# Edge sort: three wide products and one shared sum in place of sixteen fused products with running sums

## What was changed

Each round's eight ranks were eight instructions that compare, mask and sum (L388), and its eight look-ups were eight more (L370), with the two sums added afterwards. Now one wide comparison covers the eight columns, one wide product masks it with the earlier edges of the column, one wide product picks the looked-up places, the two products stand side by side in terms (128 + 125 elements per column), and one sum over both gives found. In the program's order the comparison and the mask of a round are now parted by the previous round's place.

```diff
-            same, picked = j.sb("same", [128, STREAMS, 128]), j.sb("picked", [128, STREAMS, 128])
-            rank, found, both = j.sb("rank", [128, 2, STREAMS]), j.sb("found", [128, 2, STREAMS]), j.sb("both", [128, 2, STREAMS])
+            same, terms = j.sb("same", [128, STREAMS, 128]), j.sb("terms", [128, STREAMS, 128 + NP])
+            found = j.sb("found", [128, STREAMS])
...
-                    def pick(i):
-                        n = i % 2
+                    def compare(i):
+                        at = slice(i * STREAMS, (i + 1) * STREAMS)
+                        dve.tensor_tensor(same[:, :, :], key_row[:, i % 3, :, :], key[:, at].unsqueeze(2).to_broadcast([128, STREAMS, 128]), ALU.is_equal).then_inc(ranked, 1)
+
+                    def rank(i):
+                        dve.drain()
+                        dve.tensor_tensor(terms[:, :, 0:128], same[:, :, :], const["before"][:, :].unsqueeze(1).to_broadcast([128, STREAMS, 128]), ALU.mult)
+
+                    def place(i):
+                        n, at = i % 2, slice(i * STREAMS, (i + 1) * STREAMS)
                         dve.wait_ge(looked, i + 1)
-                        for u in range(STREAMS):
-                            ins = dve.scalar_tensor_tensor(out=picked[:, u, 0:NP], in0=look_ps[n][:, u, 0:NP], scalar=1.0, in1=hot_l[:, n, u, :], op0=ALU.mult, op1=ALU.mult, accum_out=found[:, n, u:u + 1])
-                        ins.then_inc(picked_all, 1)
+                        dve.tensor_tensor(terms[:, :, 128:128 + NP], look_ps[n][:, :, 0:NP], hot_l[:, n, :, :], ALU.mult).then_inc(picked_all, 1)
                         dve.drain()
-                        dve.tensor_tensor(both[:, n, :], found[:, n, :], rank[:, n, :], ALU.add)
+                        dve.reduce_sum(found[:, :], terms[:, :, :], axis=AX.X)
                         dve.drain()
-                        at = slice(i * STREAMS, (i + 1) * STREAMS)
-                        dve.tensor_tensor(where[:, at], both[:, n, :], bad[:, at], ALU.add).then_inc(placed, 1)
+                        dve.tensor_tensor(where[:, at], found[:, :], bad[:, at], ALU.add).then_inc(placed, 1)
...
-                        for u in range(STREAMS):
-                            c = i * STREAMS + u
-                            ins = dve.scalar_tensor_tensor(out=same[:, u, :], in0=key_row[:, i % 3, u, :], scalar=key[:, c:c + 1], in1=const["before"][:, :], op0=ALU.is_equal, op1=ALU.mult, accum_out=rank[:, n, u:u + 1])
-                        ins.then_inc(ranked, 1)
+                        compare(i)
                         if i:
-                            pick(i - 1)
+                            place(i - 1)
+                        rank(i)
                         beside.vector(dve, i)
-                    pick(GROUPS - 1)
+                    place(GROUPS - 1)
```

## The program it belongs to

```
x, src, dst, edge_attr_2 = ...            # 100000 edges, 3125 nodes
agg = jax.ops.segment_sum(msg, dst, ...)  # in every graph layer
```

## Where the time went without the edit

| | |
|---|---|
| median of 3 runs | 11644.28 us (11637.09 to 11646.57) |
| profiled execution, its time and span | 11641.39 us, span 11639.7 us |
| VectorE (DVE) busy | 6039.6 us (52%) |
| GpSimd (POOL) busy | 6024.8 us (52%) |
| TensorE (PE) busy | 7436.9 us (64%) |
| scatters of the main list, L402 | 784, 814.2 us busy, mean 1038 ns |
| scatters of the gate's list, L402 | 512, 521.9 us busy, mean 1019 ns |

### Profiler output for the unedited kernel

How to read it: one execution, slowest core, us unless ns; L and a number is a source line. 1 busy time by engine, 2 the same in 40 slices (tenths; PEclk the granted TensorE clock), 3 DMA queues, 4 the chain that set the end, 5 groups by cost and what they waited for, 6 DMA issues and landing times. The chain is left out here.

```text
span 11639.7 us, 114013 instructions
## 1 busy us (share of the span) xinstructions
PE 7436.9 (64%) x32472; PEld 5901.8 (51%) x32472; DVE 6039.6 (52%) x17050; ACT 2348.4 (20%) x5596; POOL 6024.8 (52%) x6164
## 2 busy tenths in 40 slices
PE   3784185067775488836778476788629657776536
PEld 2553065055554378834666334566528545555424
DVE  6996287089986422232122235777631245554465
ACT  0331011011110155511122011144312111111001
POOL 0777557577773077715777405777510147775000
PEclk7665555578777777768899787888859877777767
DMA  1331022166666111733333602222723223447000
GB/s 39 96 94 55 10 103 81 33 200 198 197 197 114 28 21 22 21 54 93 105 105 105 66 8 54 54 54 54 43 68 112 85 76 109 109 109 83 19 4 24
DMA packets 478286, 903.72 MB, mean 78 GB/s; under 512 B 173139, under 2 KB 290029, under 8 KB 476915
## 3 DMA queue, kind: packets, MB, share of 16 engines
q0 software_dynamic: 277568, 621.62, 25.9%
q1 hardware_dynamic: 200106, 274.86, 7.3%
HBM read 827.17 MB, written 68.88 MB: 77 GB/s over the span
## 5 line engine op out<-in xcount | busy, mean ns | idle before, releaser
L581 POOL DMA_INDIRECT ee_rows<-e_table,net_mr_data x1000 | 1003.9, 1004 | 783.8 <-POOLq L1725 471.6
L581 POOL DMA_INDIRECT ge_rows<-g_table,net_mr_data x1000 | 955.8, 956 | 501.9 <-issue 302.9
L913 POOL DMA_INDIRECT ce_rows<-c_table,net_mr_data x1000 | 947.6, 948 | 333.6 <-issue 215.4
L402 POOL DMA_INDIRECT main_slots<-em_load,em_where x784 | 814.2, 1038 | 511.1 <-issue 260.8
L581 POOL DMA_INDIRECT ae_rows<-a_table,net_mr_data x752 | 720.5, 958 | 327.0 <-issue 227.1
L581 POOL DMA_INDIRECT be_rows<-b_table,bx_br_data x728 | 692.2, 951 | 295.8 <-issue 220.0
L936 PE MATMUL ce_part_ps<-ce_rows,net_eye 125*125 125x256 f32 x2000 | 587.9, 459 | 371.4 <-DMA ce_rows<-c_table,net_mr_data 371.2
L936 PEld LDWEIGHTS ce_part_ps<-ce_rows,net_eye 125*125 125x125 f32 x2000 | 453.3, 232 | 504.1 <-DMA ce_rows<-c_table,net_mr_data 417.0
L402 POOL DMA_INDIRECT gat_slots<-eg_load,eg_where x512 | 521.9, 1019 | 307.3 <-issue 167.2
L627 PE MATMUL ge_to_act<-ge_rows,net_eye 125*125 125x256 f32 x2000 | 596.1, 464 | 13.9 <-ACT ge_part L703 7.0
L627 PE MATMUL ee_to_act<-ee_message,net_eye 125*125 125x256 f32 x2000 | 561.0, 443 | 60.2 <-DVE ee_part L784 58.7
(11 more groups left out here) (1006 smaller groups left out, 18233.6 us busy)
## 6 DMA issues: line engine op xcount, KB each, us to landing
em_key_row<-main_keys SPq DMA_DIRECT2D x98, 512.0 KB
f_w<-in_L_ffn_W_dram SPq DMA_DIRECT2D x40, 1024.0 KB, 11.8
eg_key_row<-gat_keys SPq DMA_DIRECT2D x64, 512.0 KB
ce_rows<-c_table,net_mr_data POOLq DMA_INDIRECT x1000, 2.8
ee_rows<-e_table,net_mr_data POOLq DMA_INDIRECT x1000, 2.5
ge_rows<-g_table,net_mr_data POOLq DMA_INDIRECT x1000, 2.8
main_slots<-em_load,em_where POOLq DMA_INDIRECT x784
b_own_rows<-bx_kept SPq DMA_DIRECT2D x100, 125.0 KB
```

Source lines behind the costliest of these rows:

```text
L402: pool.indirect_dma_start(edge["slots"], bass.IndirectOffsetOnAxis(ap=where[:, c:c + 1], axis=0), load[:, c, :], None).then_inc(scattered, 16)
L581: pool.indirect_dma_start(rows[n][:, s, :], None, table, bass.IndirectOffsetOnAxis(ap=data[:, g, s, 0:1].bitcast(I32), axis=0)).then_inc(g ...
L913: pool.indirect_dma_start(rows[:, g % RING, s, :], None, table, bass.IndirectOffsetOnAxis(ap=data[:, g, s, 0:1].bitcast(I32), axis=0)).the ...
```

## A guess before measuring

The prediction took GpSimd's scatters to bound both sorts, with VectorE's longer rounds hidden. About 1 us for later first slots, and contention shifting perhaps 20 us either way, gave 11,647 us, range 11,620 to 11,685.

## Timing with the edit

New time over old: 1.0071, so slower.

After the change the kernel took 11724.14 us (median of 8 runs, 11717.45 to 11734.38) against 11641.86 us before (8 runs on the same chip): a ratio of 1.0071, 95% interval 1.006 to 1.0082, 82 us lost.

What follows compares the result with a forecast made beforehand.

Steps and rivals of the forecast that it cites:

- GpSimd and not VectorE sets the end: Both sorts: scatters take 10.97 and 10.86 us per round of eight; VectorE finishes some 310 and 233 us ahead.
- VectorE's round grows by 1.5 to 1.7 us: VectorE's rounds in both sorts: 4.25 us removed, 5.9 added, giving about 9.5 and 8.9 us, still below GpSimd's 10.9.
- The prices: VectorE's new instructions: about 1.2 us for a wide product, about 2.26 us for the sum of 2024 elements.
- the first slots come 0.5 us later: First round of each sort, the only slots on the path: about 0.5 us later each, 1 us in all.
- the long scatters lie beside the one-hot work: Scatters of both sorts: 94 us excess beside VectorE's one-hot work, which is kept; shifts perhaps 20 us either way.
- The way named for the other side: Scatters of both sorts: new wide products hold them back too, excess doubles, 11,740 us; chance of slower 0.18.

## Afterwards

### Why the prediction missed: the scatters wait for VectorE's instructions, and the change moved and added such waits

**Main cause.** GpSimd sets the end of both sorts. It can't start a scatter (an indirect DMA) while VectorE runs an instruction whose two inputs both lie in SBUF (or the one-hot of the tiles, which has one input there). The change put two such instructions, of about 1.2 us each, into every round in place of eight of 0.33 us that start every 0.27 us, and made the round longer; in sum the scatters exceeded their median of 0.958 us by 177 us instead of 94, and this difference of 83 us is the measured loss of 82. Beside the wide comparison alone 153 scatters were held, for 89.6 us, while beside the fused ranks that it replaced the sum was 14.6 us. The holds alone don't set the size of the loss: the round's length does too, as told below.

**That GpSimd and not VectorE sets the end** was right: after the change VectorE writes its last slots at 1232.8 us and the last scatter starts at 1419.9 us (main sort); in the gate's sort it is 2124.5 and 2297.7.

**That VectorE's round grows by 1.5 to 1.7 us** was nearly right: it grew from 7.89 to 9.69 us in the main sort (1.80) and from 7.33 to 8.70 in the gate's (1.37), each just outside. The prices were good too: 1.18 to 1.23 us for a wide product, 2.26 us for the sum. The change replaced 32 records by four and was still slower on VectorE. That the first slots come 0.5 us later was a little off: in the main sort they came at 293.1 instead of 293.0 us.

**That the long scatters lie beside the one-hot work, which stays, so that their excess of 94 us moves by 20 us at most,** was the step that failed: the excess moved by 83 us. It was read correctly from the mean and the median, but what made it was not asked. The one-hots have both their inputs in SBUF, and the new comparison and mask product share that trait. The one-hots' own part did stay (74.3 us before, 74.1 after); 89.6 us fell to the comparison and 5.9 to the mask product, where the fused ranks had cost 14.6.

**The way named for the other side, wide products that double the excess to 11,740 us,** came nearly true (11,724 us), but not for all of the new instructions. None of the 181 scatters that began beside the wide sum was lengthened. Beside the wide product out of PSUM only 6 began in the changed kernel, none lengthened; with the ranks fused again and the look-ups left wide 156 began well inside it, and none of those was either. With the gate's keys read from PSUM the comparison, as wide and as long as ever, held 0 of 59 scatters; reading SBUF it had held 59 of 59. The Trainium skill, page "SBUF — State Buffer", section "Who interferes with whom", says, with DVE for VectorE, that "A DVE instruction with two SBUF inputs contends with a GpSimd instruction that reads SBUF", and that one with at most one SBUF input, outside the 2-port modes, does not. These runs agree, with 59 of 59 against 0 of 59. The row numbers of a scatter lie in SBUF; that its start is the read of them is not shown by itself.

**Why taking the hold away doesn't give the time back.** With that hold gone in the gate's sort, its scatters' mean fell only from 1078 to 1065 ns; with the mask out of PSUM too, both in 48 of the 64 rounds, it was 1069. Undisturbed, a scatter follows the last one after 1.262 us, and the pair of one-hots takes about 1.4 us, so it catches one in nearly every round (60 of 64 in the changed kernel's gate sort) and lets it go at its own end. From there GpSimd counts steps until the next round's pair. What a VectorE round leaves over the steps made in it is lost, whichever instruction shows it: 6.62 us leave 0.31 before the change, 8.39 leave 0.82 after it, and in the kernel with both inputs moved to PSUM 8.35 leave 0.76, now all beside the one-hots. A hold in between matters when it costs a whole further step. With only the ranks wide, the comparison and the mask product each caught one, the round of 8.11 us held five steps instead of the six it has room for, and the kernel lost 212 us.

**The strongest sign: more useless VectorE work cost less than less of it.** A useless sum of 0.6 us in each round of the changed kernel cost 155 us over before, one of 1.25 us cost 79. VectorE ends ahead of the scatters with both. The longer one makes the round 1.18 us longer, nearly one scatter step, and restores the meeting of scatters and instructions, and the shorter one, which makes it 0.53 us longer, moves the mask product onto a scatter in nearly every round.

**How the loss divides.** In the main sort most of it goes with the wide ranks: with the ranks fused again and the look-ups wide the mean scatter fell from 1106 to 1061 ns (1038 before). In the gate's sort it rose from 1078 to 1088, as a round of 7.28 us leaves 0.96: there the length of the round, and not the wide ranks, goes with the loss. How much of each sort's loss belongs to the holds and how much to the round's length can't be told once for all, as each sets where the other falls. Two things stay open: the main sort's sum was not worked out from the round's length, since the dense work beside it varies its rounds; and no run kept the old order of the instructions in a round with the wide forms, so what the order alone does is not shown.

### What to carry to other kernels

When GpSimd's indirect DMAs set the time, look at their mean beside their median and at what VectorE runs when the long ones begin; a lead of VectorE doesn't make its instructions harmless. Price a new VectorE instruction there by where its inputs lie: one input from PSUM, or a sum over one tensor, cost the scatters nothing here, two from SBUF up to their whole length, and one instruction with a single SBUF input, the one-hot of the tiles, held too. And where two engines are tied once in each round, a change of the round's length can shift which instructions meet: here 0.53 us more a round cost 73 us over the changed kernel and 1.18 us more cost nothing, so try two lengths before judging a version.

### Of the hardware, not expected

- Only the start of a scatter is open to a hold. In the changed kernel a scatter that had begun 0.13 us before a mask product (1917.88 against 1918.01 us) ran on beside it in its usual 0.96 us, while one that began 0.51 us after the start of a comparison was lengthened by 0.58 us, what was left of the comparison less 0.05.
- Two holding instructions in a row without a wait between them act as one: in the changed kernel scatters that began in the long one-hot 0.88 us before the short one took over stayed held through both, by 1.05 us. The one-hot of the tiles, which has one SBUF input, holds too: all 15 scatters that began well inside it in the eight kernels. In the changed kernel two of them stayed held through the comparison behind it, by 1.49 and 1.18 us.
- Eight fused products of 128 elements with both inputs in SBUF cost little: of 307 scatters that began beside them in the kernel before 153 were held, by about 0.1 us each and by 0.14 at most, 14.6 us in all. The products start every 0.27 us, and each hold ended with the product in which it began.
